# f1 and f2 as columns, f2 spread by a product, a word's labels 128 columns apart, 528-byte table rows

**Profile.** How to read it: one execution, slowest core, us unless ns; L and a number is a source line. 1 busy time by engine, 2 the same in 40 slices (tenths; PEclk the granted TensorE clock), 3 DMA queues, 4 the chain that set the end, 5 groups by cost and what they waited for, 6 DMA issues and landing times.

```text
span 1958.0 us, 46157 instructions
## 1 busy us (share of the span) xinstructions
PE 1901.7 (97%) x16848; PEld 1668.1 (85%) x16848; DVE 1313.8 (67%) x2710; ACT 834.9 (43%) x976; POOL 120.0 (6%) x206
## 2 busy tenths in 40 slices
PE   8479999999999999999999999999999999999999
PEld 4368888888888888888888888888888888888888
DVE  5889999999999999999994222322223555555553
ACT  0566677667667667667761100000001322222222
POOL 0001111111111111111110000000000000000000
PEclk9779999999999999999999999999999999999999
DMA  8569999999999999999977001400000121111111
GB/s 304 212 228 329 331 328 326 332 331 324 330 335 322 327 334 327 324 338 330 322 281 238 18 1 44 154 2 1 1 1 7 59 56 56 56 56 56 56 56 34
DMA packets 127258, 370.44 MB, mean 189 GB/s; under 512 B 12224, under 2 KB 65664, under 8 KB 94432
## 3 DMA queue, kind: packets, MB, share of 16 engines
q1 hardware_dynamic: 126896, 369.28, 54.2%
q0 software_dynamic: 160, 0.20, 0.1%
q10 hardware_dynamic: 144, 0.10, 0.1%
HBM read 327.49 MB, written 41.94 MB: 189 GB/s over the span
## 4 chain that ended last, share of the span: by engine, by line
PE 95%; DVE 3%; issue 1%; ACT 0%; DMA 0%; SPq 0%; DVEq 0%; ACTq 0%
PE bank L980 46%; PE bank L1019 23%; PE bank L1035 23%; PE bank L934 2%; PE bank L966 1%; DVE z_region L601 1%; DVE misc L595 1%; DVE misc L609 0%; ACT misc L403 0%; DMA z_region<-in_in2T 0%; PE bank L944 0%; DVE misc L617 0%; DVE misc L644 0%; ACT z_region L390 0%; DVE misc L627 0%
## 5 line engine op out<-in xcount | busy, mean ns | idle before, releaser
L980 PE MATMUL bank<-z_region,misc 128*128 128x258 f16 x8192 | 936.3, 275 | 19.0 <-DVE misc L644 14.0
L980 PEld LDWEIGHTS bank<-z_region,misc 128*128 128x128 fp8e4 x8192 | 804.9, 98 | 139.4 <-issue 14.6
L403 ACT ACTIVATE misc<-stage_region 128x2048 uint8<-128x2048 f32 x252 | 474.2, 1905 | 106.7 <-DVE misc L632 87.8
L1019 PE MATMUL bank<-y_region,f_region 128*128 128x256 f16 x4096 | 449.1, 273 | 4.0 <-DVE misc L836 2.2
L1035 PE MATMUL bank<-stage_region,f_region 128*128 128x256 f16 x4096 | 447.3, 273 | 0.0
L1019 PEld LDWEIGHTS bank<-y_region,f_region 128*128 128x128 fp8e4 x4096 | 401.5, 98 | 51.6 <-issue 4.5
L1035 PEld LDWEIGHTS bank<-stage_region,f_region 128*128 128x128 fp8e4 x4096 | 400.7, 98 | 46.5
L609 DVE TENSOR_SCALAR misc<-f_region,nf 128x4096 uint8<-128x4096 f32 x128 | 300.4, 2347 | 0.0
L644 DVE TENSOR_SCALAR misc<-misc 128x512 uint32<-128x512 uint32 x448 | 172.3, 420 | 21.0 <-issue 12.7
L506 ACT ACTIVATE misc<-bank 128x256 f32<-128x256 f32 x32 | 9.7, 388 | 392.1 <-PE bank L1019 392.1
L644 DVE TENSOR_SCALAR f_region<-z_region 128x2048 uint32<-128x2048 uint32 x44 | 53.1, 1225 | 159.0 <-PE bank L1019 159.0
(11 more groups left out here) (96 smaller groups left out, 1039.7 us busy)
## 6 DMA issues: line engine op xcount, KB each, us to landing
stage_region<-in_adj SPq DMA_DIRECT2D x256, 1024.0 KB, 7.3
aq_d<-misc SPq DMA_DIRECT2D x64, 256.0 KB, 3.7
lt_d<-misc SPq DMA_DIRECT2D x64, 256.0 KB, 7.5
z_region<-aq_d SPq DMA_DIRECT2D x16, 1024.0 KB, 7.9
misc<-lt_d SPq DMA_DIRECT2D x64, 256.0 KB, 2.6
z_region<-in_in2T SPq DMA_DIRECT2D x8, 1024.0 KB, 15.7
y_region<-in_x SPq DMA_DIRECT2D x4, 1024.0 KB, 17.5
xt<-in_x SPq DMA_DIRECT2D x64, 64.0 KB, 2.9
```

The source lines that it names most:

```text
L403: act.activation(a[:, SLOT[k], :], stage[:, k, :], ACT.Copy, scale=float(3 << 2 * k)).then_inc(a_ready, 1)
L980: last = pe.matmul(acc(par, m), m_8[:, m, k % 2, i // HL, :, i % HL], z[:, t, m, :], start=(t == 0), stop=(t == T - 1))
L1019: last = pe.matmul(bank[4 - 4 * par + jt // 2][:, (jt % 2) * 2 * C:(jt % 2 + 1) * 2 * C], piece[:, k % RING, r, jt // HL, :, jt % HL], y[: ...
```

**Old kernel.**

- time, median of 3 runs (lowest, highest): 1957.79 us (1956.89, 1958.07)
- profiled execution, own time: 1959.78 us
- its span: 1958.0 us
- mean granted clock: 0.986 of full
- TensorE busy: 1901.7 us, 97%
- VectorE busy: 1313.8 us, 67%
- ScalarE busy: 834.9 us, 43%
- DMA over the span: 370.44 MB, 189 GB/s

**Task.**

```python
# layer 0
in_fts = inlayer2 @ W1.T                       # (8192, 256) by (256, 128)
f1 = in_fts @ w2 + b2
f2 = in_fts @ w3 + b3
logits = adj * (f1[:, None] + f2[None, :])
bias = -1e9 * (1 - (adj > 0))
coefs = softmax(leaky_relu(logits, 0.01) + bias, axis=1)
x = layernorm(x + coefs @ x)
# layer 1
x_spec = adj.T @ (x * mass[:, None])
e0 = exp(-evals0[:, None] * t[0][None, :]);  e1 = exp(-evals1[:, None] * t[1][None, :])
x = layernorm(x + adj @ ((e0[:, None, :] * e1[None, :, :]).reshape(8192, C) * x_spec))
```

**Modification.** f1 and f2 are computed as columns: each block of 128 nodes of `inlayer2` is the stationary operand and v, two columns, the moving one. f2 is turned to rows by a product, multiplied with a 0/1 pattern and spread over all partitions by 16 products with 0/1 columns, which ScalarE copies out. The four labels of a byte group now come from columns 128 apart, so ScalarE writes the edge bytes 4 bytes apart, and the nodes of a table block are consecutive; x comes from a copy laid out on the host. Table rows are padded to 264 fp16 values. The loads of the first adjacency row block are issued between those of x, and the orders of VectorE, ScalarE and TensorE in the first row blocks are others. Some small tiles move into shared memory, and the mass, ev and e1 constants change shape.

```diff
-        z_region = sb("z_region", [P, T * 2 * Z * 2], u8)
-        z = z_region[:, :].bitcast(fp16).rearrange("p (t m c) -> p t m c", m=2, c=Z)
+        z_region = sb("z_region", [P, T * 2 * ZP * 2], u8)
+        z = z_region[:, :].bitcast(fp16).rearrange("p (t m c) -> p t m c", m=2, c=ZP)
...
+        a_by_column = a.rearrange("p s (q w h) -> p s q h w", w=P, h=HL)
+        stage_by_column = stage.rearrange("p u (q h w) -> p u q h w", w=P, h=HL)
...
             def load_x(k):
-                qs = slice(k * XQ, (k + 1) * XQ)
-                sp.dma_start(x_allq[:, qs, :], x_q[:, qs, :]).then_inc(x_loaded[k], 16)
+                ts = slice(k * XT, (k + 1) * XT)
+                sp.dma_start(x_all[:, ts, :], x_p[:, ts, :]).then_inc(x_loaded[k], 16)
 
             def load_adj(ib, k):
                 sp.dma_start(stage[:, k, :], adj_t[ib, :, k * UW:(k + 1) * UW]).then_inc(adj_loaded[k], 16)
 
-            for k in range(XP):
+            load_x(0)
+            for k in CONV[:2]:
+                load_adj(0, k)
+            load_x(1)
+            for k in CONV[2:]:
+                load_adj(0, k)
+            for k in range(2, XP):
                 load_x(k)
-            sp.wait_ge(fT_loaded, 32)
-            for k in CONV:
-                load_adj(0, k)
 
...
-            act.wait_ge(f_rows_ready, FC)
-            act.dma_start(fT, f2row[P - 1:P, :].rearrange("o (t p) -> o t p", p=P)).then_inc(fT_loaded, 16)
-            act.dma_start(fQ, f2row[0:1, :].rearrange("o (q r) -> o q r", r=FW)).then_inc(fT_loaded, 16)
-            act.wait_ge(fT_loaded, 32)
-            act.dma_start(f2row[P - 1:P, :].rearrange("o (q r) -> o q r", r=FW),
-                          f2row[0:1, :].rearrange("o (q r) -> o q r", r=FW)).then_inc(f2_mended, 16)
...
+            def spread_out(qs):
+
+                for q in qs:
+                    act.wait_ge(f_spread, q + 1)
+                    act.activation(f2row[:, q * FW:(q + 1) * FW], spread_bank[q % 4], ACT.Copy
+                                   ).then_inc(f_rows_ready, 1)
...
-                act.activation(a[:, SLOT[k], :], stage[:, k, :], ACT.Copy, scale=float(3 << 2 * k)
+                act.activation(a_by_column[:, SLOT[k]], stage_by_column[:, k], ACT.Copy, scale=float(3 << 2 * k)
...
             for m in range(2):
                 split_high(0, m)
-            edge_bytes_first(0)
+            spread_out((0, 1))
             split_high(1, 0)
-            edge_bytes_first(2)
+            spread_out((2, 3))
             split_high(1, 1)
-            edge_bytes_first(1)
-            edge_bytes_first(3)
-            bank_out(0, 0, True)
+            spread_out((4, 5, 6, 7))
             for m in range(2):
                 split_high(2, m)
+            spread_out((8, 9))
+            edge_bytes_first(0)
+            spread_out((10, 11))
+            split_high(3, 0)
+            edge_bytes_first(2)
+            spread_out((12,))
+            split_high(3, 1)
+            spread_out((13, 14, 15))
+            edge_bytes_first(1)
+            for m in range(2):
+                split_high(4, m)
+            edge_bytes_first(3)
+            split_high(5, 0)
+            bank_out(0, 0, True)
             edge_bytes(1, 0)
-            for m in range(2):
-                split_high(3, m)
+            split_high(5, 1)
             edge_bytes(1, 2)
             edge_bytes(1, 1)
-            for h in (4, 5):
-                for m in range(2):
-                    split_high(h, m)
-            edge_bytes(1, 3)
-            bank_out(1, 1, True)
             for m in range(2):
                 split_high(6, m)
+            split_high(7, 0)
+            edge_bytes(1, 3)
+            split_high(7, 1)
+            bank_out(1, 1, True)
             edge_bytes(2, 0)
-            for m in range(2):
-                split_high(7, m)
             edge_bytes(2, 2)
             edge_bytes(2, 1)
...
             dve.wait_ge(v_summed, 1)
-            for k in range(KE):
-                dve.tensor_copy(vrep[:, k, 0:P - 1], bank[1][:, 2 * k:2 * k + 1].to_broadcast([P, P - 1])
-                                ).then_inc(v_ready, 1)
-                dve.tensor_copy(vrep[:, k, P - 1:P], bank[1][:, 2 * k + 1:2 * k + 2]).then_inc(v_ready, 1)
+            dve.tensor_copy(v, v_bank.rearrange("p (k m) -> p k m", m=2)).then_inc(v_ready, 1)
+            dve.wait_ge(ident_step, 2)
+            dve.reduce_max(of_place, identf[0:T, 0:T].rearrange("t (q h) -> t h q", h=HL), axis=AX.X
+                           ).then_inc(chooser_ready, 1)
+            dve.reduce_max(of_chunk, identf[0:T, 0:T].rearrange("t (q h) -> t q h", h=HL), axis=AX.X
+                           ).then_inc(chooser_ready, 1)
+            dve.wait_ge(consts_loaded, 80)
+            dve.tensor_scalar(e1[:, :], dt1, ev1[:, :], None, ALU.mult).then_inc(dve_prep, 1)
+            dve.tensor_scalar(mass[:, :], mass[:, :], YS, None, ALU.mult).then_inc(dve_prep, 1)
             dve.wait_ge(weights_loaded, 48)
-
-            def chunk_top(s):
-                dve.wait_ge(f_rows_ready, s + 1)
-                dve.reduce_max(tops[:, s:s + 1], f2row[0:1, s * FW:(s + 1) * FW], axis=AX.X).then_inc(top_step, 1)
-
-            for s in range(FC):
-                if s == FC - 3:
-                    dve.wait_ge(consts_loaded, 80)
-                    dve.tensor_tensor(e1[:, :, :], dt1.unsqueeze(1).to_broadcast([P, HL, C]),
-                                      ev1[:, :].unsqueeze(2).to_broadcast([P, HL, C]), ALU.mult
-                                      ).then_inc(dve_prep, 1)
-                    dve.tensor_scalar(mass[:, :], mass[:, :], YS, None, ALU.mult).then_inc(dve_prep, 1)
-                dve.wait_ge(f_summed, s + 1)
-                dve.tensor_scalar(f2row[:, s * FW:(s + 1) * FW], f_bank[s % 3], b_cols[:, :], None, ALU.add
-                                  ).then_inc(f_rows_ready, 1)
-                if s >= 1:
-                    chunk_top(s - 1)
-            chunk_top(FC - 1)
-            dve.wait_ge(top_step, FC)
-            dve.reduce_max(top1[:, :], tops[:, :], axis=AX.X).then_inc(top_step, 1)
+            dve.wait_ge(f_summed, 1)
+            dve.tensor_tensor(f12, f_columns, b_cols[:, :].unsqueeze(2).to_broadcast([P, 2, T]), ALU.add
+                              ).then_inc(f12_ready, 1)
+            dve.wait_ge(f12_ready, 1)
+            f2, f1 = f12[:, 0, :], f12[:, 1, :]
+            dve.reduce_max(topc[:, :], f2, axis=AX.X).then_inc(top_step, 1)
+            dve.tensor_scalar(nf1[:, :], f1, -1.0, None, ALU.mult)
+            dve.wait_ge(top_turned, 1)
+            dve.reduce_max(top1[:, :], top_row, axis=AX.X).then_inc(top_step, 1)
+            dve.wait_ge(f2_turned_ready, 1)
+            dve.wait_ge(chooser_ready, 2)
+            dve.tensor_tensor(f2_spread, f2_turned.unsqueeze(2).to_broadcast([T, P, HL]),
+                              of_place.unsqueeze(1).to_broadcast([T, P, HL]), ALU.mult).then_inc(f2_spread_ready, 1)
             dve.wait_ge(top_spread, 1)
-            dve.tensor_copy(F2[:, :], bank[1][:, 2 * KE:2 * KE + 1]).then_inc(dve_prep, 1)
+            dve.tensor_copy(F2[:, :], top_all).then_inc(dve_prep, 1)
             dve.wait_ge(dve_prep, 3)
-            dve.wait_ge(f_turned, 1)
-            f2 = bank[3][:, 0:T].rearrange("p (h q) -> p q h", h=HL)
-            f1 = bank[3][:, T:2 * T]
-
-            dve.tensor_scalar(f2s.rearrange("p (q h) -> p q h", h=HL), f2, F2[:, :], None, ALU.subtract
-                              ).then_inc(dve_prep, 1)
+            dve.tensor_scalar(f2s, f2, F2[:, :], None, ALU.subtract).then_inc(dve_prep, 1)
             dve.tensor_scalar(tmp_a, f1, F2[:, :], 0.0, ALU.add, ALU.min).then_inc(dve_prep, 1)
             dve.tensor_scalar(tmp_b, f1, F2[:, :], 0.0, ALU.add, ALU.max).then_inc(dve_prep, 1)
-            dve.tensor_scalar(nf1[:, :], f1, -1.0, None, ALU.mult).then_inc(dve_prep, 1)
 
             dve.wait_ge(act_prep, 3)
             dve.tensor_scalar(wj[:, :, :], wj[:, :, :], ZS * LO, None, ALU.mult).then_inc(dve_prep, 1)
 
...
+            def sums_and_factors():
+                for m in range(2):
+                    dve.tensor_scalar(z[:, :, m, C], wj[:, m, :], 1.0 / LO, None, ALU.mult).then_inc(dve_prep, 1)
+                dve.wait_ge(dve_prep, 9)
+                for m in range(2):
+                    dve.scalar_tensor_tensor(z[:, :, m, C + ZL], z[:, :, m, C], -LO, wj[:, m, :], ALU.mult, ALU.add
+                                             ).then_inc(dve_prep, 1)
+                dve.wait_ge(act_prep, 5)
+                for r in (row_pos, row_neg):
+                    dve.tensor_scalar(r[:, 1, :], r[:, 0, :], 1.0 / (ZS * LO * BIT_F8), None, ALU.mult
+                                      ).then_inc(dve_prep, 1)
...
+                if fresh:
+                    dve.wait_ge(f_rows_ready, FC // 2 * (j + 1))
...
             table(0, 1)
-            dve.wait_ge(f2_mended, 16)
-            compare(0, 0, True)
+            sums_and_factors()
             table_low(0, 0)
```

(206 more changed lines are left out.)

**After the run.** Change in run time: +2.6%.

| | before | changed |
|---|---|---|
| time, median | 1957.93 us of 4 runs (1956.89 to 1958.85) | 2008.26 us of 4 runs (2008.06 to 2008.82) |
| span of the profiled execution | 1958.0 us | 2006.4 us |
| TensorE busy | 1901.7 us | 1944.7 us |
| ScalarE busy | 834.9 us | 973.6 us |

The ratio is 1.0258, 95% interval 1.024 to 1.0275: the changed kernel is 50 us slower. The forecast was 1945 us, at most 1968.

A forecast was written before the change was run, and what follows sets the result against it. TensorE's products were taken to bound the kernel after the first 130 us, so opening gains reach the end. The opening's terms summed to -13 us, the longer rows counted nothing: 1945 us from 1957.93, range 1931 to 1968.

The forecast's parts named there:

- the sum: Opening, first 130 us: earlier tables, less VectorE idle time and less TensorE backlog, together -13 us.
- the pace of the new products: Opening, f1 and f2: 22 loads at half clock, then 234 in 26.7 us at 0.114 apiece; f done near 38.5.
- half clock: Start of the opening: 4.5 us at half clock, as the old products had, about 0.2 us a load.
- the 13 counted: Opening: total saving of 13 us, with VectorE's copy of the mean 10 us earlier and some 3 us less TensorE backlog.
- From f to the tables: Opening: maximum, copies and 16 adds fall away; about 4 us lead to the tables, which start at 42.5.
- VectorE's idle time: Opening, behind the tables' start: idle time, 5.8 us in one 30 us stretch, shrinks to about 4 in all.
- backlog of TensorE: End of the opening: tables end further ahead of the mean's copy, sparing TensorE some 3 us.
- hide under the tables: Opening: the 16 spreading products run under the tables, with no time counted for them.
- The 528-byte rows: Products reading table rows: 114.3 ns against 109.6 with 256 columns; counted as nothing, though up to 15 us could lie there.

The follow-up runs named there:

- experiment 5: Changed kernel with edge bytes written one after another (edges permuted) and 128 moving columns for f1 and f2 instead of 2: 1937.93 us.

**Why the prediction was wrong.**

The prediction was 1945 us, range 1931 to 1968; measured were 2008.26 us against 1957.93 before. It was on the wrong side, with 0.30 given to slower, and beyond the range. Two costs made it so, 45.0 us and 25.9 us, against a gain of 20 us from the rest of the change.

**The main cause of the outcome is one that the sum did not have: ScalarE's edge bytes written 4 bytes apart.** The prediction never priced this line of the diff. A chunk of 2048 bytes took 2.51 us instead of 1.905. With the bytes written one after another and nothing else changed, the kernel took 1963.2 us: 45 us of the 50 us loss are gone, 43 of them in the loop by the traces. The loop of 62 row blocks was balanced so closely that 0.6 us a chunk turned it from bound by TensorE (14.76 us a row block, no idle time) to bound by the alternation of ScalarE and VectorE (15.23 us). The profile before held the warning: ScalarE stood at 6 and 7 tenths and VectorE at 9 in that stage, and ScalarE's conversions were already entangled with VectorE's merges (87.8 us of ScalarE's waits on that line ended by one of them). ScalarE's busy share of 70% (208.9 of the 300 us from 300 to 600) was no reserve, as it works in turns with VectorE, which was busy for 283.4 of them.

**The step that failed in the sum was the pace of the new products.** "With 4.5 us at half clock first, as the old products had, 22 loads go by, and 234 more take 26.7 us." That took the pace of loads that stood beside 128 moving columns for loads beside 2. Measured was 0.214 us for every one of the 256, 54.7 us in all, and f ended at 62.0 us instead of 38.5. With the two columns repeated to 128 the same loads fell to 0.108 us after the first ones, the stage took 31.75 us, and the kernel gained 25.9 us.

That the new products might stay at 0.2 us a load had deserved more weight: the row of the two-column products at the start showed 0.2 us a load, and no row showed such products any faster. What holds them at this pace isn't settled. That it is the clock is inferred: the clock column reads 1.00 through the whole stretch, but the spreading products right behind it took 0.865 us a half, and such a half took 0.87 us where another kernel's trace records a clock of 0.50. The prediction's "half clock" at the start is such an inference too. In the trace of the kernel before, the old products' weight loads start 0.85 us apart up to 11.75 us and 0.43 apart from 13.86 on, and the column reads 1.00 in both stretches. With 128 moving columns a pair took 0.215 us at first and 0.108 later. With 2 columns TensorE had no gap either (54.70 us busy of 54.74), and a pair stayed at 0.214.

The kernel with contiguous bytes and narrow products came out at 1963.2 us, 18 us above the forecast of 1945. It has the slow stage, 25.9 us that the forecast didn't have, and 5.5 us less gain from the new order than the 13 counted (below), against a gain of 12.7 us from the longer rows, which the prediction counted as nothing.

**From f to the tables: right.** "About 4 us lead to the tables": 62.04 to 65.85 is 3.8 us, where the old way took from 37.6 to 47.66. In the kernels with 128 moving columns the tables began at 42.6, the time forecast (42.5).

**What the new order saves: VectorE's idle time was the term that missed.** The prediction's 13 us were tables 5 us earlier, a stretch of VectorE behind them 5 us shorter (1.5 us more work, idle time down to 4), and 3 us less backlog of TensorE. In the kernel with both costs removed the tables begin 5.0 us earlier (42.62 against 47.66). But the stretch from the first table to the second comparison for row block 2 takes 74.6 us instead of 74.2: VectorE works 66.6 us instead of 64.7 and is idle for 8.0 us, where it was idle for 9.5 before and 4 were forecast. So that comparison ends 4.6 us earlier, not 10. The transposes for row block 2 come at 123.33 instead of 130.79, 7.5 us earlier, and the 2.9 us beyond the 4.6 are the backlog as forecast.

Part of the idle time has a visible reason. The first label is ready at 77.4 us, but its transposes start at 83.86, when the mean's 128 products ahead of them in TensorE's order have ended, and VectorE stands idle for 3.5 us before its first masks. The prediction had the spreading products "hide under the tables" and counted nothing for the mean behind them. The spreading products ran from 41.6 to 67.9 us, the first at 0.43 us a half and most of them at 0.87, with a recorded clock of 0.50, and the mean's products took another 16.2. An order with the mean behind the transposes was not tried.

**The 528-byte rows: real, and left at zero.** The prediction counted nothing and allowed up to 15 us. With contiguous bytes, 528-byte rows took 1963.2 us and 516-byte rows 1975.9: 12.7 us, and 14.52 against 14.76 us a row block. In the changed kernel this gain is hidden, as its loop did not wait for TensorE. Whether it is the place where each row starts, another effect of the length, or the moved addresses of the tiles behind the table, no run here tells apart.

The account closes within the 1 us by which the kernel before differs between its measurements. From the kernel before, the rows give 12.7 us and the opening without its slow stage 7.5, together 20.2; measured with both costs removed: 1957.96 - 1937.93 = 20.0 us. The slow stage costs 25.9, the strided bytes 45.0, and 1937.9 + 70.9 = 2008.8 against 2008.3.

**What to carry to other kernels.**

Price every line of a diff that touches an instruction of the steady loop, also a changed layout without a changed amount: 0.6 us on 252 instructions of an engine that was 70% busy cost 45 us here, because it took turns with one that was 94% busy. When a wide product is turned into many narrow ones, take its pace from a row with as few moving columns (here 0.2 us a load) and not from one with the same weights (0.114); if the narrow ones run at half pace, try the columns repeated: here 64 times the columns took 23 us less. A gain can hide behind a new bound: compare the length of an undisturbed run of products as well as the total.

**What the runs showed of the hardware.**

- ScalarE, 128 x 2048 words to bytes: 1.905 us with both sides in order, 2.51 us with bytes written 4 apart (inner rows of 128), 3.82 us with words read 512 bytes apart (inner rows of 4). Bytes 4 apart cost 32% more than bytes in order.
- Weight loads of 128 fp32 columns beside 2 moving columns kept 0.214 us each for 54.7 us without a gap in TensorE's work; beside 128 moving columns they fell to 0.108 us.
- TensorE stayed at the half pace in the next stage too. The 32 halves of the spreading products took 27.67 us, 0.865 us each, with 512 columns and 64 of 128 rows; the old products with 512 columns ran at 30.27/64 = 0.473 us on average. Behind wide products, in the kernel of experiment 5, the halves began at 0.43 us with the clock column at 1.00 (41.59 to 43.74), and from about 44 us on they took 0.87 with the column at 0.50, although they followed each other with at most 0.16 us between them. Why both fell there is open.
- The clock column reads 1.00 for 0.865 us a half in the changed kernel and 0.50 for 0.87 in the kernel with 128 moving columns: here the pace of equal products was the better witness.
- Products of 258 fp16 columns: 1.9 ns less each with rows of 528 bytes than with rows of 516 (14.24 and 14.48 us for 128).
